# Written-out loops, resident rows and a batch cut into groups of 128, 128, 128, 64 and 64 in a DeepFM kernel

### Which function is being tuned?

```python
emb = emb_tables[f_idx, x_sparse]
lin = lin_tables[f_idx, x_sparse]
linear_logit = lin.sum(axis=1)
s = emb.sum(axis=1)
fm_logit = 0.5 * ((s * s).sum(axis=-1) - (emb * emb).sum(axis=(1, 2)))
h = jnp.concatenate([emb.reshape(emb.shape[0], F * D), x_dense], axis=1)
h = jax.nn.relu(h @ W0 + b0)      # 845 -> 1024
h = jax.nn.relu(h @ W1 + b1)      # 1024 -> 512
h = jax.nn.relu(h @ W2 + b2)      # 512 -> 256
dnn_logit = (h @ Wout + bout)[:, 0]
return jax.nn.sigmoid(linear_logit + fm_logit + dnn_logit)
```

### What was edited?

The hardware loops are written out. All gathered rows, turned slices, and hidden layers have buffers for the whole batch, so no gather waits for a slice to be taken, and the index list isn't copied. The batch is cut into groups of 128, 128, 128, 64 and 64 examples. All weight transfers are queued at the start, in two pieces for the second layer's weights in place of four. The bias of layer 0 becomes one more row of the tail slice (78 rows for 77), against a row of ones below the dense features, so that ScalarE's first ReLU takes two tiles at once without a bias. ScalarE squares the gathered rows, not the turned ones, and sums them in the same instruction. The matmul for the sum of embeddings moves ahead of layer 2.

```diff
-GROUP = 4
+GROUPS = [range(0, 4), range(4, 8), range(8, 12), range(12, 14), range(14, 16)]
...
-        quad_rows = sb("quad_rows", [P, QUADS, GROUP, ROW])
-        pair_rows = sb("pair_rows", [P, GROUP // 2, ROW])
+        quad_rows = sb("quad_rows", [P, QUADS, BLOCKS, ROW])
+        pair_rows = sb("pair_rows", [P, PAIRS, ROW])
+        x_t = sb("x_t", [P, SLICES, BATCH])
...
-                if i:
-                    before = ORDER[i - 1]
-                    sp.wait_ge(gathered[before], arrived(before, 1))
                 sp.dma_start(w0_sb[:, k, :], w0[k * P:k * P + P, :]).then_inc(w0_loaded[k], 16)
...
+            for n in range(2):
+                sp.dma_start(w1_sb[:, n * half:(n + 1) * half, :], w1_rows[:, n * half:(n + 1) * half, :]
+                             ).then_inc(w1_loaded[n], 16)
...
-            with pool.Fori(0, GROUPS) as g:
-                gather_group(g)
+            for g, blocks in enumerate(GROUPS):
+                if g < 2:
+                    pool.wait_ge(ids_ready, g + 1)
+                for pair in range(blocks[0] // 2, blocks[-1] // 2 + 1):
+                    gather(gathered[g][TAIL_SLICE], pair_rows[:, pair, :], pair_column(g, pair))
+                for q in range(QUADS):
+                    for b in blocks:
+                        gather(gathered[g][q], quad_rows[:, q, b, :], quad_column(g, q, b))
...
                     for m in range(M1):
-                        mm = layer(l0_out[m], w0_sb, m, k, x_t[0:n, k],
+                        mm = layer(l0_out[m], w0_sb, m, k, x_t[0:n, k, cols(g)],
                                    start=(i == 0 and m % 2 == 0), stop=(i == SLICES - 1))
...
+            def square_group(g):
+                blocks = GROUPS[g]
+                for pair in range(blocks[0] // 2, blocks[-1] // 2 + 1):
+                    nc.scalar.activation(pair_squares[:, pair, :], pair_rows[:, pair, 0:D], ACT.Square,
+                                         accum_out=pair_sq[:, pair:pair + 1])
+                for b in blocks:
+                    done = nc.scalar.activation(quad_squares[:, b], quad_rows[:, :, b, 0:D], ACT.Square,
+                                                accum_out=quad_sq[:, b:b + 1])
+                done.then_inc(squares_ready, 1)
...
+                    nc.scalar.activation(h1[:, 2 * m:2 * m + 2, cols(g)], ps1[:, m, :, 0:width], ACT.Relu
+                                         ).then_inc(h1_ready, 1)
...
-        "table": table, "slots": slots, "w0": np.asarray(L0_rec_W0), "w1": np.asarray(L0_rec_W1),
...
+        "w0": np.concatenate([np.asarray(L0_rec_W0), np.asarray(L0_rec_b0)[None, :]], axis=0),
+        "dense_t": np.concatenate([dense.T, np.ones((1, batch), dense.dtype)], axis=0), "columns": columns,
```

More of the change, by code:

```diff
@@ L22, with pair_column, quad_column @@
 BANK = 512
-GROUP = 4
+QUADS = 6
+SLICES = QUADS + 1
+TAIL_SLICE = QUADS
+ORDER = [TAIL_SLICE] + list(range(QUADS))
+GROUPS = [range(0, 4), range(4, 8), range(8, 12), range(12, 14), range(14, 16)]
+def pair_column(group, pair):
+    before = sum(len(g) // 2 * (2 * QUADS + 1) for g in GROUPS[:group])
+    return before + pair - GROUPS[group][0] // 2
+def quad_column(group, quad, block):
+    blocks = GROUPS[group]
+    return pair_column(group, blocks[0] // 2) + len(blocks) // 2 + quad * len(blocks) + block - blocks[0]
 def deepfm(nc, table, slots, w0, w1, w2, dense_t, columns, out):
@@ L29, in deepfm @@
     BATCH = out.shape[0]
-    DENSE = dense_t.shape[0]
+    EXTRA = dense_t.shape[0]
     IN, H1 = w0.shape
     H2, H3 = w2.shape
-    FEATURES = (IN - DENSE) // D
+    PAIR = P // 2
+    TAIL = PAIR + EXTRA
+    FEATURES = (IN - EXTRA) // D
     VOCAB = rows // FEATURES
[L35 to L39, removed]
     BLOCKS = BATCH // BLOCK
-    UNIT = 2 * QUADS + 1
-    GATHERS = BLOCKS // 2 * UNIT
-    GROUP_IDS = GROUP // 2 * UNIT
+    PAIRS = BLOCKS // 2
+    GATHERS = slots.shape[2]
+    FIRST = pair_column(1, GROUPS[1][0] // 2)
     M1, M2, M3 = H1 // P, H2 // P, H3 // P
[L45 to L51, removed]
+    assert D == BLOCK and QUADS * P + TAIL == IN and H3 == 2 * P
+    B1, B2 = 0, M2
     WOUT = B2 + M3
@@ L86, in deepfm @@
         warm = sb("warm", [1, 1])
[L87 to L98, removed]
+        h1 = sb("h1", [P, M1, BATCH])
+        h2 = sb("h2", [P, M2, BATCH])
+        h3 = sb("h3", [P, M3, BATCH])
+        quad_squares = sb("quad_squares", [P, BLOCKS, QUADS, D])
+        pair_squares = sb("pair_squares", [P, PAIRS, D])
+        quad_sq = sb("quad_sq", [P, BLOCKS])
+        pair_sq = sb("pair_sq", [P, PAIRS])
+        quad_lin = sb("quad_lin", [P, BLOCKS])
+        part = sb("part", [P, BLOCKS])
+        pair_part = sb("pair_part", [P, PAIRS])
+        wide = sb("wide", [P, BATCH])
+        emb_sum = sb("emb_sum", [P, BATCH])
+        s_sq = sb("s_sq", [P, BATCH])
         probs = sb("probs", [1, BATCH])
@@ L103, in deepfm @@
         ps2 = ps("ps2", [P, M2 // 2, 2, BANK // 2])
-        ps3 = ps("ps3", [P, BANK])
+        ps3 = ps("ps3", [P, M3, BANK // 2])
         ps_row = ps("ps_row", [P, BANK])
[L106 to L111, removed]
         slot_loaded = [sem(f"slot_loaded{n}") for n in range(2)]
@@ L116, in deepfm @@
         w0_loaded = [sem(f"w0_loaded{k}") for k in range(SLICES)]
-        w1_loaded = [sem(f"w1_loaded{k}") for k in range(W1_PIECES)]
+        w1_loaded = [sem(f"w1_loaded{k}") for k in range(2)]
         w2_loaded = sem("w2_loaded")
@@ L121, in deepfm @@
         id_step = sem("id_step")
[L122 to L127, removed]
+        ids_ready = sem("ids_ready")
+        gathered = [[sem(f"gathered{g}_{k}") for k in range(SLICES)] for g in range(len(GROUPS))]
         x_ready = sem("x_ready")
@@ L134, in deepfm @@
         h3_ready = sem("h3_ready")
-        taken = sem("taken")
-        sum_step = sem("sum_step")
         squares_ready = sem("squares_ready")
+        emb_step = sem("emb_step")
         emb_sum_ready = sem("emb_sum_ready")
         lin_ready = sem("lin_ready")
-        lin_wide_ready = sem("lin_wide_ready")
-        row_part_ready = sem("row_part_ready")
-        sq_sum_ready = sem("sq_sum_ready")
+        part_ready = sem("part_ready")
+        pair_part_ready = sem("pair_part_ready")
+        part_full = sem("part_full")
+        wide_ready = sem("wide_ready")
         s_done = sem("s_done")
@@ L147, in deepfm, with cols @@
         stored = sem("stored")
+        def cols(group):
+            blocks = GROUPS[group]
+            return slice(blocks[0] * BLOCK, (blocks[-1] + 1) * BLOCK)
         block = ctx.enter_context(nc.Block())
@@ L152, in _ @@
         def _(sp):
-            for n, some in enumerate((slice(0, GROUP_IDS), slice(GROUP_IDS, GATHERS))):
+            for n, some in enumerate((slice(0, FIRST), slice(FIRST, GATHERS))):
                 sp.dma_start(slot[:, :, some], slots[:, :, some]).then_inc(slot_loaded[n], 16)
-            sp.dma_start(dense[PAIR:TAIL, :], dense_t).then_inc(dense_loaded, 16)
-            sp.dma_start(w0_sb[0:TAIL, QUADS, :], w0[QUADS * P:IN, :]).then_inc(w0_loaded[QUADS], 16)
+            sp.dma_start(x_t[PAIR:TAIL, TAIL_SLICE, :], dense_t).then_inc(dense_loaded, 16)
+            sp.dma_start(w0_sb[0:TAIL, TAIL_SLICE, :], w0[QUADS * P:IN, :]).then_inc(w0_loaded[TAIL_SLICE], 16)
             sp.dma_start(col[:], columns).then_inc(col_loaded, 16)
-            for i, k in enumerate(ORDER[1:]):
-                if i:
-                    before = ORDER[i - 1]
-                    sp.wait_ge(gathered[before], arrived(before, 1))
+            for k in range(QUADS):
                 sp.dma_start(w0_sb[:, k, :], w0[k * P:k * P + P, :]).then_inc(w0_loaded[k], 16)
             w1_rows = w1.rearrange("(m p) n -> p m n", p=P)
[L166 to L175, removed]
+            half = M1 // 2
+            for n in range(2):
+                sp.dma_start(w1_sb[:, n * half:(n + 1) * half, :], w1_rows[:, n * half:(n + 1) * half, :]
+                             ).then_inc(w1_loaded[n], 16)
             sp.dma_start(w2_sb[:], w2.rearrange("(m p) n -> p m n", p=P)).then_inc(w2_loaded, 16)
-            sp.wait_ge(probs_ready, GROUPS)
+            sp.wait_ge(probs_ready, len(GROUPS))
             sp.dma_start(out.rearrange("(a b) -> a b", a=1), probs[:]).then_inc(stored, 16)
@@ L183, in _, with gather @@
         def _(pool):
-            def gather(slice_, dst, index):
+            def gather(done, dst, at):
                 pool.indirect_dma_start(
                     out=dst, out_offset=None, in_=table,
[L187 to L208, removed]
-            with pool.Fori(0, GROUPS) as g:
-                gather_group(g)
+                    in_offset=bass.IndirectOffsetOnAxis(ap=row_id[:, at:at + 1], axis=0),
+                ).then_inc(done, 16)
+            for g, blocks in enumerate(GROUPS):
[6 more added lines that the diff above has]
+                        gather(gathered[g][q], quad_rows[:, q, b, :], quad_column(g, q, b))
         @block.vector
@@ L215, in _ @@
```

(218 more changed lines are left out.)

38 lines of the change are left out of this document (2 added, 36 removed).

### What does the profiler show before the change?

One profiled execution on the slowest core, in us unless ns is written; L12 is line 12 of the kernel. 1 busy time (PEld: TensorE's weight loads), 2 busy tenths in 40 slices (PEclk: granted clock), 3 DMA queues, 4 the chain that ended last, 5 costly groups with the idle time before them and its releaser, 6 DMA issues.

```text
span 152.2 us, 2252 instructions
## 1 busy us (share of the span) xinstructions
PE 108.6 (71%) x808; PEld 103.1 (68%) x808; DVE 33.5 (22%) x140; ACT 23.7 (16%) x74; POOL 98.6 (65%) x108
## 2 busy tenths in 40 slices
PE   0048557628681699996999993296999947629994
PEld 0047547617671698995998983186998947529993
DVE  2221101110663110112760011106621101116500
ACT  3000000000430033000714000004333000006233
POOL 0577777777777777777777777777777777720000
PEclk9999996995997589999999999959999995996999
DMA  2742355336565611111111111111101111110000
GB/s 43 234 130 61 129 151 151 74 94 155 116 182 113 197 13 13 13 13 13 13 13 13 13 13 13 13 14 14 14 12 12 17 14 14 13 9 0 0 0 1
DMA packets 6614, 8.08 MB, mean 53 GB/s; under 512 B 2425, under 2 KB 4729, under 8 KB 6612
## 3 DMA queue, kind: packets, MB, share of 16 engines
q1 hardware_dynamic: 3284, 6.29, 14.1%
q0 software_dynamic: 3328, 1.76, 9.7%
HBM read 8.05 MB, written 0.00 MB: 53 GB/s over the span
## 4 chain that ended last, share of the span: by engine, by line
POOL 61%; issue 24%; PE 9%; DMA 3%; POOLq 1%; DVE 1%; ACT 0%; ACTq 0%
POOL quad_rows L185 56%; PE ps L316 8%; POOL pair_rows L185 5%; DMA quad_rows<-table,group_id 2%; DMA slot<-slots 1%; POOLq L61 1%; POOLq L209 0%; PE ps_row L367 0%; ACT probs L399 0%; POOLq L196 0%; DVE x_t L266 0%; PE ps_row L363 0%; PE ps_row L370 0%; PE ps L359 0%; DVE group_id L230 0%
## 5 line engine op out<-in xcount | busy, mean ns | idle before, releaser
L185 POOL DMA_INDIRECT quad_rows<-table,group_id x96 | 90.8, 945 | 29.3 <-issue 29.3
L316 PE MATMUL ps<-x_t,w_sb 128*128 128x128 f32 (+1 forms) x448 | 65.8, 314 | 36.5 <-DVE x_t L266 26.8
L316 PEld LDWEIGHTS ps<-x_t,w_sb 128*128 128x128 f32 (+1 forms) x448 | 62.1, 225 | 40.2 <-DVE x_t L266 29.5
L316 PE MATMUL ps<-h,w_sb 128*128 128x128 f32 x320 | 38.8, 284 | 5.0 <-DMA w_sb<-w 5.0
L316 PEld LDWEIGHTS ps<-h,w_sb 128*128 128x128 f32 x320 | 38.2, 200 | 5.4 <-issue 5.4
L384 ACT ACTIVATE h<-ps,col 128x128 f32<-128x128 f32 x56 | 16.6, 372 | 123.3 <-PE ps L316 123.3
L266 DVE STREAM_TRANSPOSE x_t<-quad_rows 128x128 f32<-128x128 f32 x24 | 7.4, 310 | 94.7 <-DMA quad_rows<-table,group_id 94.7
L185 POOL DMA_INDIRECT pair_rows<-table,group_id x8 | 7.7, 960 | 6.4 <-issue 6.4
L297 DVE TENSOR_REDUCE sq_sum<-x_sq 128x128 f32<-128x768 f32 x4 | 6.0, 1491 | 4.6 <-ACT x_sq L392 4.6
L276 DVE TENSOR_REDUCE emb_sum<-x_t 128x128 f32<-128x768 f32 x4 | 6.0, 1492 | 2.4 <-PE ps L316 2.4
L247 DVE COPY group_id<-row_id 128x4 int32 (+1 forms) x28 | 4.7, 168 | 0.0
(11 more groups left out here) (26 smaller groups left out, 14.5 us busy)
## 6 DMA issues: line engine op xcount, KB each, us to landing
w_sb<-w SPq DMA_DIRECT2D x11, 512.0 KB, 3.6
quad_rows<-table,group_id POOLq DMA_INDIRECT x96, 2.5
w_sb<-w SPq DMA_DIRECT2D x1, 308.0 KB
pair_rows<-table,group_id POOLq DMA_INDIRECT x8
slot<-slots SPq DMA_DIRECT2D x1, 78.0 KB, 2.7
col<-columns SPq DMA_DIRECT2D x1, 72.5 KB, 4.0
slot<-slots SPq DMA_DIRECT2D x1, 26.0 KB, 2.2
dense<-dense_t SPq DMA_DIRECT2D x1, 26.0 KB
```

Of the source, the lines that this page charges most:

```text
L185: pool.indirect_dma_start(out=dst, out_offset=None, in_=table, in_offset=bass.IndirectOffsetOnAxis(ap=index, axis=0),).then_inc(gathered[s ...
L316: return nc.tensor.matmul(ps_, w[0:rhs.shape[0], k, m * P:m * P + P], rhs, start=start, stop=stop, skip_group_check=True)
```

### How long did it take before?

| what | value |
|---|---|
| time, median of 3 runs | 154.22 us (152.48 to 154.74) |
| span of the profiled execution (first to last instruction; the page gives no other time for it) | 152.2 us |
| GpSimd busy | 98.6 us (65%), 108 instructions |
| TensorE matmul busy | 108.6 us (71%), 808 instructions |
| TensorE weight loads busy | 103.1 us (68%), 808 instructions |
| VectorE, ScalarE busy | 33.5 us (22%), 23.7 us (16%) |
| chain that ended last | GpSimd 61%, issue 24%, TensorE 9%, DMA 3% |
| mean granted TensorE clock, full speed = 1 | 0.922 |

### What did the forecast say?

GpSimd's gathers bound the kernel before; TensorE was to become the limit at the end: 116.2 us plus 45.6 for two groups of 64, less about a microsecond, plus 2 for sigmoid and store, near 162 us, range 146 to 167.

### Did it help?

Change in run time: +7.7%.

The changed kernel is slower: the ratio to the kernel before is 1.077, with a 95% interval of 1.064 to 1.090. The profiled execution took 164.57 us with a span of 162.8 us, against 152.2 us before.

A forecast was written before the change was run, and what follows sets the result against it.

The forecast's parts named there:

- the weight load holds the pace: TensorE, narrow groups: loads of 128 weight columns keep a record near 0.11 us at 64 columns, the matmul hidden under it.
- The sum: TensorE's end: 116.2 us plus 45.6 for two groups of 64, less about a microsecond, plus 2: near 162 us.
- shorter final rows: End of the two groups of 64: final rows, put at about 1.3 us a group, save about a microsecond.
- The strongest way to the other side: TensorE's tail: pace halves to 0.06 us at 64 columns, end at about 145 us; faster by over 2% had 0.34.
- open term: TensorE, narrow groups: the price of a matmul of 64 columns decides, 0.112 us a record expected against 0.06.
- The risks named: Weights queued all at once may hold up the first gathers, longer code its fetching; both only add, no size given.

### Why was the prediction right?

The prediction was 162 us, slower; the ratio of 1.077 on the 154.22 us of before is 166.1 us, within the range of 146 to 167, and the profiled execution took 164.57 us. The median of all four runs, 175.44 us, lies above that range, and so do two of the four runs (184.25 and 185.20 us).

**The main cause.** The narrow groups save no TensorE time, and there is one more of them. A matmul of 64 columns took 0.112 us a record, as one of 128 does (12.72 against 12.77 us for 112 records in one run), since each loads 128 fresh columns of weights. So, at full clock, the batch costs TensorE five passes of about 22.7 us instead of four. With both narrow groups at the end, TensorE is busy almost without a gap from 115.4 us on (22.61 of the first 22.70 us), and the end is set by 2 x 22.7 us of it and no longer by the last gather at 132.84. With four groups of 128 and all the rest of the change kept, the time is back at 153.63 us, 0.998 of before (0.993 to 1.004).

**That the weight load holds the pace** was read from two rows of the kernel before: 200 ns for a load of 128 columns and 82 for one of a single column. The difference, 118 ns, is near the pace of 112. (The 200 is a mean over both clock levels; the median is 192, which leaves 110.) That the load and not the matmul under it sets this pace was an inference, and at 128 columns those rows can't tell: there four records with a load of one column took 0.44 us (115.39 to 115.83), 0.11 each, as well. The runs bore it out at 64. With the narrow groups loading 64 weight columns (half of the hidden units left out, records and moving columns unchanged), a load lasted 138 ns in place of 192, a record took 0.059 us and the kernel 146.77 us in its single run; and in the changed kernel itself records of 64 moving columns with a load of one column took 0.055 us each. The Trainium skill, "TensorE: Matmul & The Clock Gate", section "LDWEIGHTS (loading the stationary operand)", gives columns / 1.2 in ns for a weight load, however many rows it has; by this rule an estimate is 107 ns for 128 columns and 53 for 64. The pace of a record agrees within 6 ns (112 and 59) at a granted clock of 1.00; with the two narrow groups first in the batch, at half the pace, 128 columns took 0.21 us, which the rule doesn't give.

**The sum.** The prediction let TensorE start the narrow groups at 116.2 us, gave each 192 x 0.112 us and a final row of 1.3, took off about a microsecond for shorter final rows, and added 2 us for sigmoid and store, which makes 162.8. Measured: start at 115.39, final sigmoid at 160.88 (45.5 us for two groups, where the sum had 45.6 less a microsecond), end of the span at 162.8 (1.9 us). That it meets the span so closely is in part luck: the start came 0.8 us earlier, and the microsecond of shorter final rows hardly came at all. The sum also adds up to the end of the span, while the time stands above it, by 1.8 us here (164.57 beside 162.8); the prediction had no term for that. The gathers kept their 1.25 us, and the last was issued at 132.84, where the prediction left it at 133.61.

**The strongest way to the other side** was a pace of 0.06 us and an end at about 145 us. The run with half of the weight load in the narrow groups made that pace true (0.059 us) and had a span of 144.9 us. So the chain of the argument was right, and its open term was what holds the pace at 64 columns.

**The risks named** were all weights queued at once and longer code. Neither cost time at the end: with the batch in four groups of 128 and all else of the change kept, the kernel has both and is level with before. The weights did reach TensorE in time; its first matmul starts at 12.8 us instead of 9.7, and the third group still ends 0.8 us earlier than before.

**What the prediction did not name** is that the order of the groups decides. The same five groups in the order 128, 64, 64, 128, 128 took 0.997 of before (0.991 to 1.003): the extra 22 us of TensorE fit into waits for gathers that follow. The loss is thus not the fifth pass by itself but the fifth pass where no wait is left to take it. Nor did it price the clock: with the two narrow groups first, TensorE went at half pace for 92 us and the kernel took 172.23 us.

### What carries over to other kernels?

Narrowing the last piece of the batch shortens the tail only if the work behind the last arrival shrinks with it; where each matmul loads fresh weights, first find from the rows whether the load or the moving columns set the pace, since where the load sets it a narrower piece costs the same and there are more of them. When one engine feeds another, add up the second engine's busy time over each of the last pieces, and compare it with the time in which the piece's data arrive: here 22.7 us of TensorE stood against 13 x 1.25 = 16.2 us of gathers. An extra pass was free where its engine would have waited and kept its pace: the same split cost 8% at the end, nothing in the middle, and 12% at the start, where a record took twice as long.

### What did the runs show of the hardware that was not expected?

With the two narrow groups first, TensorE ran without a gap from 11.3 us and still kept 0.21 us a record until about 104 us, some 8 us into the first wide group; after that it was 0.11, and stayed so (112 records of the next group in 12.77 us). That is a factor of about two over some 92 us of unbroken work, in a kernel that took 172.23 us (ratio 1.118), where the same groups with the narrow ones in the middle took 0.997 of before. There, the narrow groups followed directly on a wide one at full pace, and kept 0.112 us for 45 us. The Trainium skill, "TensorE: Matmul & The Clock Gate", section "What's actually happening", says that the throttled state is the default and that activity releases it; the start at half pace agrees with that, while here the two narrow groups, busy from 11.3 to 96 us, did not see it released. That the clock is what halved the pace is inferred: in the narrow groups a weight load lasted 333 ns and a matmul record 421, against 192 and 275 after the rise, and just these 333 and 421 stand in a stretch of the run with the narrow groups in the middle where the granted clock reads 0.50. The granted clock in the rows reads 1.00 over the whole run with the narrow groups first, and no run here tested it apart; why it stayed low through both narrow groups there is open.
